# Graph network on one core: attention stage with VectorE's small steps grouped ahead of its four additions, TensorE's sums ahead of its expansions, ScalarE's exponential ahead of its copy

### What is the reference?

```python
logit = leaky_relu(es[src] + ed[dst], 0.2)
p = exp(logit - mx[dst]) * mask
den = segment_sum(p, dst)
out = segment_sum(p[..., None] * x[src], dst)      # 8 heads of 16, each with its own p
```

### Which lines change?

On VectorE the selection's four steps become functions of their own. In one turn it runs terms (t-3), less (t-4), logits (t-3), spread (t-1) and slope (t-3), then the four additions (t-6). dv gets two buffers, and the semaphore of the selection is split in three (dv, lg, lk). On TensorE the sums of group t-5 stand ahead of the expansions of t-2, and on ScalarE the exponential of t-4 ahead of the copy of t-3. GpSimd's code is the same.

```diff
@@ -984,7 +984,7 @@
         xe = flat(K.outside[:, :, :])[:, 0:RG * U * XW].rearrange("p (b u c) -> p b u c", b=RG, u=U)
         keyrow = ph.sb("keyrow", [P, RG, U * P], BF16)
         keyT = ph.sb("keyT", [P, RG, U * P], BF16)
-        dv = ph.sb("dv", [P, U, S2])
+        dv = ph.sb("dv", [P, 2, U, S2])
         keyhot = ph.sb("keyhot", [P, RG, U, P])
         logit = ph.sb("logit", [P, U, H])
         leaky = ph.sb("leaky", [P, U, H])
@@ -996,8 +996,8 @@
         sum_ps = [[ph.ps(f"sum_ps{b}{q}", [P, 2, XR]) for q in range(U // 2)] for b in range(2)]
         s_xe = [ph.sem(f"xe{b}") for b in range(RG)]
         s_kr = [ph.sem(f"kr{b}") for b in range(RG)]
-        s_kh, s_hot, s_kT, s_dst, s_sc, s_arg, s_p, s_px, s_sum, s_acc = (
-            ph.sem(n) for n in ("kh", "hot", "kT", "dst", "sc", "arg", "p", "px", "sum", "acc"))
+        s_kh, s_hot, s_kT, s_dst, s_dv, s_lg, s_lk, s_arg, s_p, s_px, s_sum, s_acc = (
+            ph.sem(n) for n in ("kh", "hot", "kT", "dst", "dv", "lg", "lk", "arg", "p", "px", "sum", "acc"))
         block = ph.block()
         key = T.key.rearrange("(j u) e -> j (u e)", u=U)
 
@@ -1029,7 +1029,7 @@
         @block.vector
         def _(dve):
 
-            windows = Windows(nc, dve, mybir.EngineType.DVE, K.reg_kw, KWINDOWS - 1, U, 2 * RG, 7)
+            windows = Windows(nc, dve, mybir.EngineType.DVE, K.reg_kw, KWINDOWS - 1, U, 2 * RG, 6)
 
             def spread(j, b):
                 dve.wait_ge(s_kr[b], filled(j, b, RG, 16))
@@ -1037,25 +1037,31 @@
                     dve.wait_ge(s_hot, j - RG + 1)
                 dve.tensor_scalar(keyT[:, b, :], keyrow[:, b, :], K.part1[:, 0:1], None, ALU.is_equal).then_inc(s_kT, 1)
 
-            def select(j, b, step):
-                if step == -1:
-                    dve.wait_ge(s_dst, j + 1)
-                    if past(j, 1):
-                        dve.wait_ge(s_arg, j)
-                    dve.tensor_reduce(dv[:, :, :], dst_ps[b % 2][:, :, :].rearrange("p u (t c) -> p u c t", t=TERMS),
-                                      AX.X, ALU.add).then_inc(s_sc, 1)
-                elif step == 0:
-                    dve.wait_ge(s_xe[b], filled(j, b, RG, 16 * U))
-                    dve.wait_ge(s_sc, j * 3 + 1)
-                    dve.tensor_tensor(logit[:, :, :], xe[:, b, :, XR:XW], dv[:, :, 0:H], ALU.add).then_inc(s_sc, 1)
-                elif step == 1:
-                    dve.wait_ge(s_sc, j * 3 + 2)
-                    dve.scalar_tensor_tensor(leaky[:, :, :], logit[:, :, :], SLOPE0, logit[:, :, :], ALU.mult, ALU.max).then_inc(s_sc, 1)
-                else:
-                    dve.wait_ge(s_sc, j * 3 + 3)
-                    if past(j, RG):
-                        dve.wait_ge(s_p, j - RG + 1)
-                    dve.tensor_tensor(arg[:, b, :, :], leaky[:, :, :], dv[:, :, H:S2], ALU.subtract).then_inc(s_arg, 1)
+            def terms(j, b):
+                dve.wait_ge(s_dst, j + 1)
+                if past(j, 2):
+                    dve.wait_ge(s_arg, j - 1)
+                dve.tensor_reduce(dv[:, b % 2, :, :], dst_ps[b % 2][:, :, :].rearrange("p u (t c) -> p u c t", t=TERMS),
+                                  AX.X, ALU.add).then_inc(s_dv, 1)
+
+            def logits(j, b):
+                dve.wait_ge(s_xe[b], filled(j, b, RG, 16 * U))
+                dve.wait_ge(s_dv, j + 1)
+                if past(j, 1):
+                    dve.wait_ge(s_lk, j)
+                dve.tensor_tensor(logit[:, :, :], xe[:, b, :, XR:XW], dv[:, b % 2, :, 0:H], ALU.add).then_inc(s_lg, 1)
+
+            def slope(j, b):
+                dve.wait_ge(s_lg, j + 1)
+                if past(j, 1):
+                    dve.wait_ge(s_arg, j)
+                dve.scalar_tensor_tensor(leaky[:, :, :], logit[:, :, :], SLOPE0, logit[:, :, :], ALU.mult, ALU.max).then_inc(s_lk, 1)
+
+            def less(j, b):
+                dve.wait_ge(s_lk, j + 1)
+                if past(j, RG):
+                    dve.wait_ge(s_p, j - RG + 1)
+                dve.tensor_tensor(arg[:, b, :, :], leaky[:, :, :], dv[:, b % 2, :, H:S2], ALU.subtract).then_inc(s_arg, 1)
 
             def add(j, b, u, w):
                 dve.wait_ge(s_sum, j * U + u // 2 * 2 + 2)
@@ -1066,17 +1072,23 @@
 
             def tick(t, h, has):
                 slot = lambda skew: (h - skew) % RG
-                if has(7):
-                    w = windows.of(t - 7, (h - 7) % (2 * RG))
-                for u in range(U):
-                    if has(7):
-                        add(t - 7, slot(7), u, w[u])
-                    if has(1) and u == U - 1:
-                        spread(t - 1, slot(1))
-                    if has(3):
-                        select(t - 3, slot(3), u - 1)
-
-            ticks(dve, GROUPS, 2 * RG, 7, tick)
+                if has(6):
+                    w = windows.of(t - 6, (h - 6) % (2 * RG))
+                if has(3):
+                    terms(t - 3, slot(3))
+                if has(4):
+                    less(t - 4, slot(4))
+                if has(3):
+                    logits(t - 3, slot(3))
+                if has(1):
+                    spread(t - 1, slot(1))
+                if has(3):
+                    slope(t - 3, slot(3))
+                if has(6):
+                    for u in range(U):
+                        add(t - 6, slot(6), u, w[u])
+
+            ticks(dve, GROUPS, 2 * RG, 6, tick)
             dve.wait_ge(s_acc, KSTEPS)
 
         @block.scalar
@@ -1099,7 +1111,7 @@
                     act.wait_ge(s_sum, (j - RG + 1) * U)
                 act.activation(keyhot[:, b, :, :], hot_ps[b % 2][:, :, :], ACT.Copy).then_inc(s_kh, 1)
 
-            pipeline(act, GROUPS, RG, [(4, keep), (5, exponentials), (0, load)])
+            pipeline(act, GROUPS, RG, [(4, exponentials), (3, keep), (0, load)])
 
         @block.tensor
         def _(pe):
@@ -1109,7 +1121,7 @@
                 w = windows.of(j, b)
                 pe.wait_ge(s_kT, j + 1)
                 if past(j, 2):
-                    pe.wait_ge(s_sc, (j - 1) * 3 - 2)
+                    pe.wait_ge(s_dv, j - 1)
                 for u in range(U):
                     last = pe.matmul(dst_ps[b % 2][:, u, :], keyT[:, b, u * P:(u + 1) * P],
                                      K.edm[:, ds(w[u], 1), :].rearrange("k a c -> k (a c)"), start=True, stop=True)
@@ -1129,7 +1141,7 @@
                     pe.matmul(sum_ps[b % 2][u // 2][:, u % 2, :], keyhot[:, b, u, :], px[:, b % 2, u, :],
                               start=True, stop=True).then_inc(s_sum, 1)
 
-            pipeline(pe, GROUPS, RG, [(2, expand), (5, sums)])
+            pipeline(pe, GROUPS, RG, [(5, sums), (2, expand)])
 
 
 def node_update(nc, K, T, acc):
```

### What does the profiler show before the change?

The page is one execution under the profiler, slowest core; times in us unless marked ns, Lnnn a source line. Parts: engine busy times, 40 slices in busy tenths (PEclk is TensorE's granted clock), DMA queues, the critical chain, the costliest instruction groups (busy, mean ns, idle before and its releaser), DMA issues. The chain is left out here.

```text
span 5219.6 us, 102507 instructions
## 1 busy us (share of the span) xinstructions
PE 3377.8 (65%) x17643; PEld 2297.6 (44%) x17644; DVE 3805.1 (73%) x11391; ACT 1168.9 (22%) x2421; POOL 3396.2 (65%) x2907
## 2 busy tenths in 40 slices
PE   5322222221477777556888788788877888777868
PEld 2111111111366666543555455455545555555547
DVE  7686555556688888786877777777777777777764
ACT  3100000001322222523222222222222222222221
POOL 3677777777334334004888888888777888878870
PEclk9655555555688888768999999999999999999989
DMA  6566666664466666437888888888888888888875
GB/s 186 174 192 193 194 194 193 193 191 127 100 150 152 149 150 142 140 98 207 183 178 181 178 179 180 180 178 181 179 177 177 182 177 178 180 176 182 179 148 155
DMA packets 714037, 891.76 MB, mean 171 GB/s; under 512 B 112381, under 2 KB 544481, under 8 KB 713726
## 3 DMA queue, kind: packets, MB, share of 16 engines
q0 software_dynamic: 217200, 396.10, 37.7%
q1 hardware_dynamic: 439758, 392.80, 26.5%
q10 hardware_dynamic: 56976, 101.87, 6.5%
HBM read 652.30 MB, written 238.06 MB: 171 GB/s over the span
## 5 line engine op out<-in xcount | busy, mean ns | idle before, releaser
L1623 POOL DMA_INDIRECT sums<-msg_bsum,k_sidx x831 | 1322.9, 1592 | 287.5 <-issue 236.4
L1760 PEld LDWEIGHTS msg_both_ps<-msg_onehot,msg_hid 128*128 128x128 f32 x3712 | 552.3, 206 | 1219.1 <-DVE msg_bsum L1667 694.4
L1637 POOL DMA_INDIRECT msg_ga<-ab,k_bsrc x832 | 828.1, 995 | 348.2 <-issue 202.0
L1773 PE MATMUL msg_pre_ps<-msg_rw,msg_lt 128*128 128x512 f32 x1856 | 1030.9, 639 | 9.0 <-DMA msg_rw<-ab 9.0
L1725 ACT ACTIVATE msg_low_ps<-msg_xs 128x512 f32<-128x512 f32 x928 | 558.0, 601 | 1989.2 <-DVE msg_xs L1694 1981.0
L680 POOL DMA_INDIRECT max_xe<-rows,l_index x832 | 810.4, 974 | 261.1 <-issue 253.1
L1760 PE MATMUL msg_both_ps<-msg_onehot,msg_hid 128*128 128x64 f32 x3712 | 616.9, 292 | 513.6 <-DVE msg_bsum L1667 501.0
L1704 DVE TENSOR_TENSOR msg_hid<-msg_xs,msg_low_ps 128x512 f32<-128x512 f32 x928 | 634.5, 684 | 90.2 <-ACT msg_low_ps L1725 71.2
L1762 PE MATMUL msg_both_ps<-msg_hid,msg_same 128*128 128x256 f32 x1856 | 654.5, 437 | 0.0
L1693 DVE TENSOR_TENSOR msg_xs<-msg_pre_ps,msg_ga 128x256 f32<-128x256 f32 x928 | 388.8, 419 | 363.3 <-issue 170.8
L1023 POOL TENSOR_TENSOR att_px<-l_outside,att_p 128x544 f32<-128x544 f32 x257 | 288.8, 1124 | 466.5 <-PE att_sum_ps L1129 415.8
(11 more groups left out here) (297 smaller groups left out, 4935.9 us busy)
## 6 DMA issues: line engine op xcount, KB each, us to landing
msg_rw<-ab SPq DMA_DIRECT2D x928, 128.0 KB
l_outside<-xe SPq DMA_DIRECT2D x1028, 72.0 KB, 2.7
xe<-max_xe SPq DMA_DIRECT2D x104, 576.0 KB, 3.1
max_src<-srcs ACTq DMA_DIRECT2D x104, 512.0 KB, 4.0
att_keyrow<-key ACTq DMA_DIRECT2D x257, 128.0 KB, 3.5
msg_lt<-in_efT SPq DMA_DIRECT2D x928, 32.0 KB
rows<-node_rows SPq DMA_DIRECT2D x50, 288.0 KB
max_begin<-begin ACTq DMA_DIRECT2D x104, 128.0 KB, 2.6
```

Of the source, the lines that this page charges most:

```text
L1623: pool.indirect_dma_start(T.sums[k % 2], bass.IndirectOffsetOnAxis(ap=K.sidx[:, k:k + 1], axis=0), bsum[:, (k + 1) % SB, :], None, compute ...
L1637: pool.indirect_dma_start(ga[:, (k + 1) % RB, :], None, T.ab, bass.IndirectOffsetOnAxis(ap=K.bsrc[:, k:k + 1], axis=0)).then_inc(s_ga[k % ...
L1760: pe.matmul(fwd_ps[u % 2][:, q * WIN:(q + 1) * WIN], hid[:, b % 2, u, HID + q * P:HID + (q + 1) * P], onehot[:, b, u, :], start=True, stop ...
L1773: pe.matmul(pre_ps[u % 2][:, :], lt[:, b, u, :], rw[:, b % 2, u, :], start=True, stop=True).then_inc(s_pre, 1)
```

### How fast was the old version?

| | |
|---|---|
| time, median of 3 runs (lowest to highest) | 5218.32 us (5217.58 to 5225.06) |
| profiled execution: its time, its span | 5221.5 us, 5219.6 us |
| VectorE busy over the span | 3805.1 us, 73% |
| GpSimd busy | 3396.2 us, 65% |
| TensorE matmul busy | 3377.8 us, 65% |
| attention stretch 1470 to 1570 us: busy of VectorE, TensorE, GpSimd, ScalarE | 86.0, 73.6, 39.3, 28.3 us of 100 |
| mean granted TensorE clock over the span | 0.807 |

### Did it help?

The edit cost 3.4% of the run time.

| | before | after |
|---|---|---|
| time, median | 5218.17 us | 5397.21 us (5395.26 to 5398.22) |
| ratio, 95% interval | | 1.034, 1.0322 to 1.0357 |
| span of the profiled execution | 5219.6 us | 5396.4 us |
| first to last start of the product | 726.1 us | 906.6 us |
| one group (by 256 distances) | 2.84 us | 3.54 us |

The kernel is 179 us slower, and the attention stage accounts for it: 906.6 - 726.1 = 180.5 us. A time is the median of its runs; each ratio is to the kernel before as it was timed beside those runs (5214.12 us for the first four experiments, 5208.99 us for the last two). The second is the spread, with the idle time before it that the keys' landing ended (us, times).

What follows compares the result with a forecast made beforehand. VectorE was taken to bound the attention stage: 0.90 us of steps plus 1.74 of additions make 2.64, with registers 2.94 us, 0.10 more than before; times 257, 27 us slower, so 5243 us, range 5178 to 5320.

Steps and rivals of the forecast that it cites:

- the 0.5% forecast: Whole kernel: 27 us slower, at 5243 us; slower was given a chance of 0.60.
- VectorE sets the pace: Attention stage: VectorE takes 2.84 us a group, 2.41 with registers plus 0.43 of steps under GpSimd's product.
- The product starts as the last small step is under way: VectorE's early SBUF steps: product starts some 0.6 us after the argument, beside the additions; nearly all of 0.43 us goes.
- the case which the prediction held against itself: Slow side, VectorE against GpSimd: product starts before the last SBUF step, costing up to 1 us per group.
- Four additions in a row: VectorE's turn: additions 0.51 us apart, 1.74 us in all; with five steps of 0.90 us, 2.64 us.
- TensorE, GpSimd, ScalarE and the loads have slack: Other engines and loads: new orders only lengthen distances off the path, so no added time at this pace.
- The sum forecast: VectorE's turn with registers: 2.94 us, 0.10 us more than before; times 257, 27 us slower.
- The strongest way to the other side: VectorE's additions some 0.43 us apart: turn 2.40, with registers 2.70 us, near 5182 us; faster by over 0.2% had 0.27.

Runs made afterwards that it cites:

- the first four experiments: Changed kernel with key load first, 5264.27 us; spread behind additions, 5287.62; TensorE's order back, 5385.58; kernel before with new TensorE and ScalarE orders, 5371.36 us.
- the last two: Changed kernel with key load first and TensorE's order put back, 5259.7 us; that kernel with the reduction between first and second addition, 5211.43 us.

### Why the direction was right and the size far off

What happened: on ScalarE's queue the load of the keys stands behind an exponential, and the change made that exponential wait for an argument which VectorE makes two turns later than before. The keys then went out too late, VectorE waited for them, and its spread (the step that uses them) fell under GpSimd's product. With that load alone put ahead of the exponential the changed kernel took 5264 us in place of 5397, so about 133 of the 179 us are this (by the ratios to the kernel before, 2.4 of 3.4%). The remaining 50 us (1.0%) go when, besides, TensorE's old order is back and the reduction is moved ahead and put between two additions: 5211 us, the time of the kernel before within 0.2%. Of these two the order gave nothing by itself (5260 against 5264 us); the reduction gave 48 us. The direction was not luck alone: with the keys in time the kernel is still 1.0% slower, twice the 0.5% forecast.

- *VectorE sets the pace: 2.84 us a group, of which 0.30 is the register load and 0.43 the delay of steps that lie under GpSimd's product.* This holds for the kernel before. The slow steps there were leaky and logit (508 and 380 ns on average for 0.18 undisturbed).
- *The product starts as the last small step is under way, so nearly all of the 0.43 us goes.* It holds in undisturbed turns: the product starts 0.97 us after the reduction, the last step at 0.82. From the argument to the product pass 0.70 us, for an estimate of 0.6. But the margin is 0.15 us. As soon as the spread waited for its keys it fell under the product: 616 ns on average for 353 undisturbed, 0.26 us per group back. That is the case which the prediction held against itself, a product that starts before the last small step, at up to 1 us a group. A spread that began 0.28 us into a product of 1.11 us took 0.98 us, to 0.15 us past its end, while the additions, which read PSUM, stayed at 295 ns. The Trainium skill ("SBUF — State Buffer", section "SBUF: two separate sides") says that VectorE and GpSimd share a pair of SBUF ports: a VectorE instruction with two SBUF inputs or in a two-port mode, and a GpSimd instruction, lock each other out, whichever starts first holding the pair to its end. The trace agrees in the main: the spread ended behind the product, though by 0.15 us and not by the 0.35 us that it takes by itself.
- *Four additions in a row cost 3 x 0.51 + 0.21 us, the five steps 0.90 us, the turn 2.64 us.* The trace has 2.54 us: steps 0.94, additions 1.60, as inside the loop the distances are 0.43, 0.51 and 0.43 us and not 0.51 throughout. The distance had been read at the end of the stage, where VectorE has additions alone, and it was near, not exact. The turn grew by 0.43 us over the 2.11 of before, and that growth is real cost: with the reduction put between two additions a turn was 0.31 us shorter and the kernel 48 us faster.
- *TensorE, GpSimd, ScalarE and the loads have slack, and the new orders there lie off the path.* This is the step that failed: the loads had slack, and ScalarE's new order took it. The exponential moved from group t-5 to t-4, while VectorE finishes the argument one turn later. The key load, behind it in the same queue, lost well over a turn of its lead over the spread, 7.2 us before and 3.5 us after (medians): the argument at 1805.57 us, the load at 1806.12, its keys not before 1809.09. In undisturbed turns the load goes out 0.82 us into a turn of 2.54 and the spread is due 0.56 us into the next, which leaves 2.28 us for a landing of 3.2 (median; 3.5 before). That gave 0.32 us of waiting and 0.26 us of stall per group, 0.58 x 257 = 149 us by the trace and 133 us by the run. Of TensorE's part, the new order, the step held for the changed kernel (put back alone, 5386 us for 5397); under VectorE's old order the new orders on TensorE and ScalarE together cost 3.0% (5371 us).
- The sum forecast was +0.10 us a group, 27 us; the measured growth is 0.70 us. By the traces it is +0.43 for the turn, +0.32 for the keys, and -0.43 + 0.26 for the delays under the product, together 0.58, with 0.12 us per group that these rows don't place.
- *The strongest way to the other side*, additions in a row at 0.43 us, came true for two of the three distances. The additions took 0.14 us less than forecast and the steps 0.04 more; these 0.10 us a turn were lost under the late load.

### What carries over to other kernels?

When a step on an in-order queue is moved ahead of others, or is made to wait for something that comes later, list everything that stands behind its wait, transfers above all, and compare the lead they keep with their time to landing. The Trainium skill ("DMA: Bandwidth & Descriptors", section "Rules for kernel authors") advises to give a DMA out early and wait for it late. The trace agrees: with 7.2 us between the two the landing of 3.5 us was hidden, with 3.5 us for a landing of 3.2 VectorE waited in about half of the turns. A transfer that needs only a free buffer, and nothing of its turn's work, is better put first in its queue's turn; here that brought 133 us. And where steps of one engine form a chain, put an independent one into the gap: the reduction between two additions brought 48 us.

### What did the runs show of the hardware that was not expected?

- A late step can pay twice: of the 0.58 us that the late keys cost per group, 0.32 was the wait and 0.26 the spread falling under GpSimd's product.
- An addition of 0.30 us that waits for the one ahead starts 0.43 or 0.51 us after it, alternating; why the distance differs within one row of four stays open.
- TensorE's granted clock fell in the slower kernel: a mean of 0.86 of 2.4 GHz from 1470 to 1570 us before and 0.71 after, both means between its levels of 1.2 and 2.4 GHz, with its matmuls busy 73.6 and 68.2 us of 100. With it the mean matmul of the sums went from 349 to 395 ns over the stage. VectorE waited for sums 1.3 us in the whole stage, so no wait of the engine that sets the pace is seen to come from it; whether it moved the product's start is not shown.
